# Offset convolutions read from the image on chip, three stack buffers, and Fourier weights loaded in portions

### What does this kernel compute?

```python
def _L1_conv_ref(x, offset_w, offset_b, mask_w, mask_b, dcn_w):
    offset = conv2d(x, offset_w, offset_b)                  # 3x3, 18 maps
    mask = sigmoid(conv2d(x, mask_w, mask_b))               # 3x3, 9 maps
    # each of 9 taps of each pixel: a bilinear sample of x at the tap's place
    # plus its offset, times the mask, contracted with dcn_w
    return deform_conv2d(x, offset, mask, dcn_w)
...
x = x + _L0_conv_ref(_gn(x), w_qkv, rel_h, rel_w)           # window attention
x = x + _L1_conv_ref(_gn(x), offset_w, offset_b, mask_w, mask_b, dcn_w)
x = x + _L2_conv_ref(_gn(x), w1, w2, lin1_w, lin1_b, lin2_w, lin2_b)   # Fourier layer
x = x + _L3_conv_ref(_gn(x), w_hidden, b_hidden, w_dw, b_dw, w_out, b_out)
```

### What does the change do?

The convolution reads the normalised image on chip: nine taps per tile, each with a matmul per quarter, and two times three more for the rows that a neighbouring quarter holds. The image still goes to memory, for the far stage alone. There are three stack buffers, offsets and split corners have two buffers each, so that tile j+2 is prepared in tile j; tiles 0 and 1 and four convolutions stand ahead of the first spread. The corners are stored in two halves, and the stack is loaded by the sync engine in four transfers. GpSimd stores the pixels of three of the six row groups. The convolution's constants and the fixed rows of one stack are loaded during the attention. The Fourier weights have memory of their own and are loaded in portions between the sampling steps; the sync engine turns the rows, and those of the last tile are loaded at the start of the Fourier stage.

```diff
                 load_values(w)
+                if NROW <= w < NROW + len(early_loads):
+
+                    to, source, loaded = early_loads[w - NROW]
+                    sp.dma_start(to, source).then_inc(loaded, 16)
...
+STACKS, EARLY = 3, 1
...
+        def load_stack(eng, j):
+
+            eng.wait_ge(stored(j), 32 * ((j + 1) // 2) if j else 32)
+            if j >= STACKS:
+                eng.wait_ge(mix_done, Q * DSTEPS * (j - STACKS + 1))
+            for first, end in ((0, 16), (16, DATA)):
+                for half in range(2):
+                    n = NROWS // 2
+                    eng.dma_start(stack[j % STACKS][ROWTILE * half + first:ROWTILE * half + end, :, :, :, :].rearrange("p b t m i -> p (b t) (m i)"),
+                                  corner_d[j, n * half:n * half + n, :].rearrange("(g r) (h n) -> (r h) g n", r=3, n=DPX)[first:end, :, :]).then_inc(stack_in[j % STACKS], 16)
...
+            def load_weights(first, end, steps):
+
+                for n, (to, source) in list(enumerate(weights.loads))[first:end]:
+                    sp.wait_ge(sample_done, steps + n - first)
+                    sp.dma_start(to, source).then_inc(weights.loaded, 16)
...
+            for i in range(3):
+                store_pixels(sp, i)
+            load_patch(0)
+            store_maps(2)
+            load_stack(sp, 0)
+            load_stack(sp, 1)
+            load_patch(1)
+            store_maps(3)
             sp.wait_ge(xn_done, 3)
-            store_below(image_out[1])
...
-            load_slab(0)
-            load_slab(1)
-            load_slab(2)
-            store_pixels(0)
-            store_pixels(1)
-            store_maps(1)
-            store_pixels(2)
-            load_patch(0)
-            load_slab(3)
-            store_maps(2)
-            load_slab(4)
-            for i in range(3, DTILES):
-                store_pixels(i)
-            for t in range(1, DTILES):
+            store_image()
+            for t in range(2, DTILES):
                 load_patch(t)
-                if t + 4 < DTILES:
-                    load_slab(t + 4)
                 if t + 2 < DTILES:
                     store_maps(t + 2)
...
-
-            sp.wait_ge(conv_done, DTILES)
-            for g in range(DTILES):
-                sp.wait_ge(pixels_out[g], 16 * pixel_dmas(g))
-            last = DTILES - 1
-            sp.wait_ge(stack_in[last % 2], 32 * ((last + 1) // 2))
-            following.load_tables(sp)
-            following.load_weights(sp, following.weights_in)
+                load_stack(sp, t)
+                if t == 3:
+                    for g in range(DTILES):
+                        sp.wait_ge(pixels_out[g], 16 * pixel_dmas(g))
+                    following.load_tables(sp)
+                if t >= 3:
+                    load_rows(t - 3)
+                load_weights(4 * (t - 2), 4 * (t - 2) + 2, DSTEPS * (t - 1) + 3)
+                store_rows(t - 2)
+                load_weights(4 * (t - 2) + 2, 4 * (t - 2) + 4, DSTEPS * (t - 1) + 6)
+            load_rows(DTILES - 3)
+            store_rows(DTILES - 2)
+            load_rows(DTILES - 2)
+            store_rows(DTILES - 1)
 
...
-            def conv(j, kx):
-                if kx == 0:
+            def conv(j, ky, kx):
+
+                if ky == 1 and kx == 0:
+                    wait(pe, maps_ready, j)
+                last = ky == 2 and kx == 2
+                first = DR * j + ky - 1
+                r0, r1 = max(first, 0), min(first + DR, QROWS)
+                for b in range(Q):
+                    own = slice(C * b, C * b + C)
+                    mm = nc.tensor.matmul(cps[own, W * (r0 - first):W * (r1 - first)], wself[own, 3 * ky + kx, :], xn[own, r0:r1, kx + 1:kx + 1 + W],
+                                          start=(ky == 1 and kx == 0), stop=(last and 0 < j < DTILES - 1))
+                if last and 0 < j < DTILES - 1:
+                    mm.then_inc(conv_done, 1)
+
+            def conv_across(j):
+
+                for kx in range(3):
                     if j == 0:
-
-                        norm.wait_ready(pe)
-                        pe.wait_ge(const_in, 16 * len(loads))
-                    pe.wait_ge(slab_in[j % 3], 48 * (j // 3 + 1))
-                    wait(pe, maps_ready, j)
-                for b in range(Q):
-                    mm = nc.tensor.matmul(cps[C * b:C * b + C, 0:DPX], wconv[:, kx, :], slab[:, b, DR * j:DR * j + DR, kx + 1:kx + 1 + W],
-                                          start=(kx == 0), stop=(kx == 2))
-                if kx == 2:
-                    mm.then_inc(conv_done, 1)
+                        mm = nc.tensor.matmul(cps[:, 0:W], wacross[:, 0, kx, :], xn[:, QROWS - 1, kx + 1:kx + 1 + W], start=False, stop=(kx == 2))
+                    else:
+                        mm = nc.tensor.matmul(cps[:, DPX - W:DPX], wacross[:, 1, kx, :], xn[:, 0, kx + 1:kx + 1 + W], start=False, stop=(kx == 2))
+                mm.then_inc(conv_done, 1)
+
+            def turn_maps(j):
+                pe.wait_ge(maps_ready, j + 1)
+                if j:
+                    pe.wait_ge(hats_ready, HATS * j - 1)
+                for a in TURNS:
+                    nc.tensor.matmul(mps[a][0:NROWS, 0:DPX], to_rows[:, a, :], maps[j][:, :, :].rearrange("p m i -> p (m i)"), start=True, stop=True).then_inc(turned_maps, 1)
 
             def turn(i):
...
             def spread(s):
                 t, k = divmod(s, DSTEPS)
                 if k == 0:
-                    if t == 0:
-
-                        pe.wait_ge(first_stack, 48)
-                    else:
-                        pe.wait_ge(stack_in[t % 2], 32 * ((t + 1) // 2))
+                    pe.wait_ge(stack_in[t % STACKS], stack_until(t))
+                    if t == EARLY:
+                        pe.wait_ge(stacks.late_bars, 32 * (STACKS - EARLY))
...
@@ -868,23 +918,33 @@
 
             norm.gather(pe)
             pe.wait_ge(pads_done, 3)
+            pe.wait_ge(xn_done, 1)
+            turn(0)
+            norm.wait_ready(pe)
+            pe.wait_ge(dconsts.loaded, 16 * len(dconsts.loads))
+            taps = [(ky, kx) for ky in (1, 0, 2) for kx in range(3)]
+            for ky, kx in taps[0:3]:
+                conv(0, ky, kx)
+            pe.wait_ge(xn_done, 2)
+            turn(1)
+            for ky, kx in taps[3:]:
+                conv(0, ky, kx)
+            conv_across(0)
+            pe.wait_ge(const_in, 16 * len(loads))
+            turn_maps(0)
+            turn(2)
             pe.wait_ge(xn_done, 3)
-            for i in range(3):
-                turn(i)
-            for kx in range(3):
-                conv(0, kx)
-
-            pe.wait_ge(maps_ready, 1)
-            for a in TURNS:
-                nc.tensor.matmul(mps[a][0:NROWS, 0:DPX], to_rows[:, a, :], maps[0][:, :, :].rearrange("p m i -> p (m i)"), start=True, stop=True).then_inc(turned_maps, 1)
-            for kx in range(3):
-                conv(1, kx)
+            for ky, kx in taps:
+                conv(1, ky, kx)
+            turn_maps(1)
             turn(3)
-            for kx in range(3):
-                conv(2, kx)
-            for i in range(4, DTILES):
-                turn(i)
-            pe.wait_ge(bars_in, 64)
+            for ky, kx in taps:
+                conv(2, ky, kx)
+            turn(4)
+            for ky, kx in taps:
+                conv(3, ky, kx)
...
+            pe.wait_ge(stacks.bars_in, 32 * EARLY)
             spread(0)
...
                     if t == DTILES - 1 and k >= 5:
                         contract(t, k - 5, 0, THIRD // 2)
-                    if t == 0 and 1 <= k < 4:
-                        conv(3, k - 1)
-                    if t + 4 < DTILES and k >= 5:
-                        conv(t + 4, k - 5)
+                    if t < 2:
+                        conv(t + 4, *taps[k])
+                    if t < 2 and k == DSTEPS - 1:
+                        conv(t + 4, *taps[DSTEPS])
+                        if t == 1:
+                            conv_across(t + 4)
+                    if t == 3 and k == 7:
...
-            biased, highs, prepared = {(0, 4): 3}, {(0, 1): 1, (1, 0): 2}, {(0, 3 + part): (2, part) for part in range(4)}
+
+            biased, highs, prepared = {(0, 0): 3}, {(0, 5): 2}, {(0, part): (2, part) for part in range(4)}
             for t in range(1, DTILES - 2):
-                prepared.update({(t, 1 + part): (t + 2, part) for part in range(4)})
-                highs[t, 6] = t + 2
+                prepared.update({(t, part): (t + 2, part) for part in range(4)})
+                highs[t, 5] = t + 2
...
-
-            load_maps(1)
...
+            for i in range(EARLY, STACKS):
+                for to in stacks.bar_rows(i):
+                    pool.dma_start(to, stacks.bars).then_inc(stacks.late_bars, 16)
+            store_pixels(pool, 3)
+            store_high(pool, 1)
+            load_maps(2)
+            store_rest(pool, 1)
+            for i in range(4, DTILES):
+                store_pixels(pool, i)
```

(151 more changed lines are left out.)

148 lines of the change are left out of this document (67 added, 81 removed).

### What did one profiled run look like?

How to read it: one execution, slowest core, us unless ns; L and a number is a source line. 1 busy time by engine, 2 the same in 40 slices (tenths; PEclk the granted TensorE clock), 3 DMA queues, 4 the chain that set the end, 5 groups by cost and what they waited for, 6 DMA issues and landing times. The chain is left out here.

```text
span 530.6 us, 14359 instructions; the slowest of 8 cores (516.6 to 530.6 us)
## 1 busy us (share of the span) xinstructions
PE 400.6 (75%) x5629; PEld 282.1 (53%) x5629; DVE 348.6 (66%) x763; ACT 286.9 (54%) x894; POOL 217.9 (41%) x183
## 2 busy tenths in 40 slices
PE   0666989999999999627457779999540397679997
PEld 0445767767777677412124445555320397338885
DVE  3635989999999999740346478889530050565875
ACT  0355989989999899523267468765300011152331
POOL 0007879888988897301044363543011300013000
PEclk9995999999999999955759799989875558888999
DMA  5194970000000000069588445435995110041000
GB/s 126 54 190 138 224 196 29 25 24 17 25 25 26 16 25 24 1 160 216 151 195 201 129 115 132 127 108 116 179 202 110 36 42 4 1 108 51 1 17 31
DMA packets 40534, 47.71 MB, mean 90 GB/s; under 512 B 8874, under 2 KB 35815, under 8 KB 40263
## 3 DMA queue, kind: packets, MB, share of 16 engines
q1 hardware_dynamic: 35336, 34.40, 27.2%
q0 software_dynamic: 3328, 11.16, 8.5%
q10 hardware_dynamic: 1794, 1.14, 1.0%
HBM read 31.94 MB, written 12.67 MB: 84 GB/s over the span
## 5 line engine op out<-in xcount | busy, mean ns | idle before, releaser
L440 ACT ACTIVATE at_probs<-at_sc,at_nmx 128x196 f32<-128x196 f32 x288 | 121.1, 433 | 22.2 <-DVE at_nmx L322 21.8
L291 POOL TENSOR_TENSOR at_probs<-at_probs,at_rs 128x784 f32<-128x784 f32 x72 | 113.7, 1579 | 24.2 <-DVE at_rs L327 24.2
L519 PE MATMUL at_pt<-ident,at_probs 128*98 128x128 f32 x576 | 77.8, 278 | 6.3 <-DVE at_pts L332 3.3
L519 PEld LDWEIGHTS at_pt<-ident,at_probs 128*98 128x98 f32 x576 | 60.5, 128 | 28.2 <-issue 24.7
L322 DVE TENSOR_REDUCE at_nmx<-at_sc 128x4 f32<-128x784 f32 x72 | 69.3, 962 | 3.1 <-PE at_sc L507 3.0
L964 ACT ACTIVATE dn_mix<-dn_mps 128x432 f32<-128x432 f32 x96 | 46.5, 534 | 39.2 <-PE dn_mps L837 39.1
L506 PE MATMUL at_sc<-at_k_pairs,at_qw 128*128 128x196 f16 x288 | 58.1, 259 | 10.3 <-DVE at_qw L224 8.1
L1066 DVE TENSOR_SCALAR dn_mix<-dn_mps 128x432 f32<-128x432 f32 x96 | 53.4, 595 | 18.2 <-PE dn_mps L837 18.1
L440 ACT ACTIVATION_READ_ACCUMULATOR at_probs<-at_sc,at_nmx 128x1 f32 x288 | 60.6, 210 | 0.0
L224 POOL TENSOR_TENSOR at_qw<-at_q_pairs,at_hm_wide 128x512 f16<-128x512 f16 x36 | 41.7, 1162 | 40.8 <-DMA at_q_pairs<-attention_queries 40.8
L507 PE MATMUL at_sc<-at_rel_pairs,at_qw 128*128 128x196 f16 x288 | 57.6, 254 | 0.0
(11 more groups left out here) (202 smaller groups left out, 686.1 us busy)
## 6 DMA issues: line engine op xcount, KB each, us to landing
slab<-in_w SPq DMA_DIRECT2D x4, 1024.0 KB, 20.2
slab<-deform_image SPq DMA_DIRECT2D x18, 200.0 KB, 5.6
at_vs<-attention_values SPq DMA_DIRECT2D x72, 49.0 KB
dn_offs<-deform_maps POOLq DMA_DIRECT2D x5, 486.0 KB, 5.6
deform_corners<-dn_split POOLq DMA_DIRECT2D x5, 486.0 KB, 4.4
dn_stack<-deform_corners POOLq DMA_DIRECT2D x10, 243.0 KB, 6.3
at_q_pairs<-attention_queries SPq DMA_DIRECT2D x12, 192.0 KB, 6.6
dn_patch<-deform_pixels SPq DMA_DIRECT2D x6, 384.0 KB
```

The lines of the kernel that those rows point to most:

```text
L291: nc.gpsimd.tensor_tensor(probs[s][p][:, :, :, :], probs[s][p][:, :, :, :], rs[s][:, 2 * p:2 * p + 2, :].unsqueeze(3).broadcast_to([P, 2, ...
L440: nc.scalar.activation(probs[s][p][:, b, j, :], sc[p][:, b, NK * j:NK * j + NK], ACT.Exp, bias=nmx[s][:, 2 * p + b, j:j + 1], accum_out=su ...
L519: mm = nc.tensor.transpose(pt[b % 2][0:HK, o:o + P], probs[s][p][:, b % 2, j, HK * c:HK * c + HK], ident)
```

### How fast was the old version?

| what | before |
|---|---|
| time, median of 3 | 532.89 us (532.38 to 535.58) |
| the profiled execution's own time | 532.73 us |
| span of its slowest core (of all cores) | 530.6 us (516.6 to 530.6) |
| PE busy | 400.6 us, 75% |
| DVE busy | 348.6 us, 66% |
| ACT busy | 286.9 us, 54% |
| POOL busy | 217.9 us, 41% |

### What happened to the run time?

Change in run time: -2.8%.

The kernel became faster by a little under half of what was forecast: 518.49 us (median of 4 runs, 516.11 to 522.25) against 534.03 us of the kernel before on the same chip. The ratio is 0.9716, with a 95% interval of 0.9644 to 0.9787. The profiled execution took 516.11 us. In some executions the cores of one die run at a lower clock and the time is some per cent longer; the times in this text leave those out.

What follows compares the result with a forecast made beforehand. Bounds named: preparation before the first sampled tile (2 us gained), waits for later tiles' stacks (15 us) and passage to the Fourier stage (17 to 18 us). Together 34 to 35 us of 532.89 us: 498 us, range 487 to 511 us.

Steps and rivals of the forecast that it cites:

- The passage to the Fourier stage: From the last residual to TensorE's restart in the Fourier stage: about 12 us instead of 29.6 us, counted as 17 to 18 us.
- The waits for stacks: TensorE in the sampling, behind the first spread: 10.6 us of 20.1 us fall away with stacks made two tiles ahead.
- The issue waits: TensorE in the sampling: 5.4 us of "issue", beginning while weight loads are being issued, should fall away too.
- The added taps: Convolutions in the sampled tiles: 12 more taps take some 2 us back from the gain.
- The sampling: Sampled tiles: fewer stack and issue waits and low-clock restarts, less some 2 us for taps; counted as 15 us.
- The preparation: Ahead of the first spread: conv starts near 233 us, four nine-tap tiles fill TensorE until about 268 us; 2 us gained.
- The way to a slower kernel: Portions delay stack loads and instruction fetches, five tile changes wait 6 us each, first spread 15 us later; about 540 us; slower: 0.02.

### Why was the prediction half right and its gain too large?

**The gain was forecast at 34 to 35 us and was 15.5 us, mainly since the Fourier weights, loaded in portions between the sampling steps, hold up TensorE's instructions and so slow the sampling by about as much as the earlier stacks speed it up.** With all weights moved behind the sampling and nothing else changed, the sampling took 110.5 us in place of 121.1 us (medians of the 8 cores; 119.1 us before the change).

**The passage to the Fourier stage: right.** It was said to shrink by 17 to 18 us, since the last rows no longer queue behind 4 MB of weights. From the last contraction to the first Fourier matmul it took 12.5 us after 29.4 us, and with the weights put back behind the sampling it took 33.9 us. Of what is left, 5.8 us lie between the last work ahead of the branch and the engines' restart. The Trainium skill, page "Runtime: NRT & Kernel Launch", section "Instruction fetch mechanics", says that a taken branch breaks the sequential fetch of instructions; the 5.8 us are in keeping with that, and no run here took the branch away.

**The waits for stacks: right.** 10.6 us of them, behind the first spread, were said to fall away with stacks made two tiles ahead. TensorE's waits for them in the slowest core shrank to 1.5 us, and from 10.7 us to nothing in the median of the cores. Part of this is owed to the slower sampling: in a kernel with the weights behind the sampling and only three of the nine taps in the sampled tiles, 3.2 us of them came back.

**The issue waits: wrong, and the main miss.** The one wait of 5.4 us, in which TensorE stood still for nothing that the page of the profile names, was said to vanish, since it began while the weights were being loaded. The cause was well read, but the weights had not gone: they had been moved into the sampling, and the waits came with them. They grew from 4.6 to 10.3 us per core and shrank to 2.6 us with the weights behind the sampling. What TensorE lacks in them is instructions: each of the 36 waits in the 8 cores ends 1.3 to 1.8 us behind a 16 KB block of an instruction queue. The clock falls as well: it was 0.72 in the stretch around one wait, and the same eight matmuls took 1.51 us behind it and 0.85 us later. Of the 10.6 us that the portions cost, 7.7 us are the waits themselves; TensorE was also busy for 3.5 us longer with the same matmuls. The Trainium skill, page "Runtime: NRT & Kernel Launch", section "Instruction fetch mechanics", says that an engine's sequencer fetches its next instructions through a DMA queue of its own and that this is mostly hidden. Of the 152 blocks of the 8 cores 116 were hidden here, so the trace agrees with the word "mostly"; the other 36 cost 10.3 us per core, at a DMA share of 1.05 in the stretch shown.

**The added taps: mis-sized.** They were put at 2 us in the sampling and counted as 12; two sampled tiles of nine taps stand in place of three of three, so 9 are added, and three matmuls across quarters. Leaving out 12 taps, six of the nine in each of the two tiles, and the matmuls across quarters shortened the sampling by 4.9 us where the weights came behind it, and by 1.8 us where the portions were in it. No run left out just the 9. In tile 1 a tap and a contraction share a step, which then takes 2.9 us (2.1 us in tile 0). The sum also left out a wait that came with the change, and stays with three taps: TensorE waits 2.5 us in all ahead of a convolution for ScalarE to read the maps of the one before it, 0.2 us before the change.

**What the shortfall is made of.** The sampling was to shrink by 15 us and grew by 2, which is 17 of the 19 us that are missing. The portions are 10.6 us of the 17. With them out, the sampling fell by 8.6 us; with the 12 taps out too, it took 105.6 us, 13.5 us less than before the change, where the forecast without its 2 us for the taps is a fall of 17 us. The remaining 3.5 us are not split up by a run; the waits for stacks and for ScalarE just named stand there. In the other order the taps are worth 1.8 us and the portions 13.7 us, as each cost partly hides behind the other.

**The preparation: wrong by 3 us.** It was to shrink by 2 us and grew by 1.1 us. The convolutions filled TensorE to 268.2 us, as said, at 6.04 us a tile (about 6.5 was forecast; the 4.07 us that the forecast read as three taps with a wait between are the same three taps at the granted clock of 0.50, and 2.15 us at 1.00). But the first stack's load, put at nothing, stood behind the maps of tile 2 in the sync engine's order, and TensorE waited another 4.0 us. With that load put ahead, the first spread came 3.3 us sooner; the whole did not become measurably faster.

The way to a slower kernel named portions that hold up stack loads and instruction fetches. The second half of it came true, at a third of the price it was given (10.6 us for five waits of 6 us).

### What carries over to other kernels?

When a large load is moved out of a gap into a stage where the compute engines are busy, its cost moves with it: count what the full DMA engines do to that stage, instruction fetches and clock included, before the gap's time is booked as gain. Here the move was worth 21.4 us in the gap and cost 10.6 us in the stage. A wait that the profile puts down to issue beside a full DMA share is a hint that the loads, not the engine's own work, have to be spread, and the packets of the instruction queues tell whether it is so; thinner portions (128 KB for 512 KB) halved those waits, though they gave back only 3.5 us of the stage.

### What did the runs show of the hardware that was not expected?

A 16 KB block of TensorE's instructions takes 1.3 us to move (median) while weights are loaded beside it, and 1.2 us in the sampling without weights. But beside the weights it starts late, in the longest wait 4.3 us after TensorE had stopped. So a weight load delays an engine that needs none of its data yet.

A nine-tap convolution over four quarters with 32 x 32 weights takes 6.04 us a tile, 0.67 us a tap, and a tap with 96 x 32 weights before took 0.72 us (2.15 us for three). So four matmuls that use 32 rows of the array each take about as long side by side as four that use 96, and eight matmul records of the contraction, which use all 128, take the same 0.85 us as eight of the convolution between the sampling steps: rows that stay unused save no time. The Trainium skill, page "TensorE: Matmul & The Clock Gate", part "Packing small matmuls", describes such concurrent 32 x 32 tiles, and the trace agrees (72 matmul records of 0.48 us each in 6.04 us).
